# All logits before the outputs of three batches, with three transposed-z buffers and a ring for z

## What was changed

It makes the transposes, Gram matrices and logits of batches 0, 1 and 2 one after the other with no outputs between; the outputs of batch 0 stand with batch 3, and those of batches 1, 2 and 3 follow its last logits. For that there are three buffers of transposed z (batch 3 takes that of batch 0), and z itself lives in a ring of four pairs. Transposes of the first three batches, and outputs of the last three, use four banks in turn instead of two. The second half of batch 3 is loaded into the place of the folded weights, after the fold, which now comes in batch 2. GpSimd computes some row factors and takes x + xn for ten pairs instead of four; the subtraction of the weights' shift goes to ScalarE, and all of z is made by ScalarE. The first expert's rows are transposed after the last output. The order on ScalarE is changed to match and isn't shown; nor is a shorter form of the variances.

```diff
-GROUPS = ((0, 0, 4), (0, 4, 8), (0, 8, J), (1, 0, JH), (1, JH, J), (2, 0, JH), (2, JH, J), (3, 0, JH), (3, JH, J))
-
-
-Z_ON_DVE = ((0, 0), (0, 2), (0, 4))
-XN_ON_POOL = ((0, 0), (0, 1), (0, 2), (0, 3))
+GROUPS = ((0, 0, 2), (0, 2, 8), (0, 8, J), (1, 0, JH), (1, JH, J), (2, 0, JH), (2, JH, J), (3, 0, JH), (3, JH, J))
+
+
 EVERY_PAIR = tuple((b, k) for b in range(NB) for k in range(PAIRS))
-Z_ON_ACT = tuple(p for p in EVERY_PAIR if p not in Z_ON_DVE)
-XN_ON_ACT = tuple(p for p in EVERY_PAIR if p not in XN_ON_POOL)
+XN_ON_POOL = EVERY_PAIR[0:PAIRS + 2]
+XN_ON_ACT = EVERY_PAIR[PAIRS + 2:]
+
+
+RING = 4
+ZT_OF = (0, 1, 2, 0)
...
-        z = two("z", [P, J, C], stack=early)
-        xs = two("xs", [P, J, C], stack=early)
-        zT_hi, zT_lo = [], []
-        for q in range(2):
-            zT_hi.append(sb(f"zT_hi{q}", [P, KC, T], F32R, early))
-            zT_lo.append(sb(f"zT_lo{q}", [P, KC, T], F32R, early))
+        xs = [sb("xs0", [P, J, C], stack=early)]
+        z = sb("z", [P, RING, 2, C], stack=early)
+        zT_hi, zT_lo = [None] * 3, [None] * 3
+
+        def transposed(q):
+            zT_hi[q] = sb(f"zT_hi{q}", [P, KC, T], F32R, early)
+            zT_lo[q] = sb(f"zT_lo{q}", [P, KC, T], F32R, early)
+
+        transposed(1)
+        xs.append(sb("xs1", [P, J, C], stack=early))
+        transposed(2)
         xs.append(sb("xs2", [P, J, C], stack=early))
...
+        transposed(0)
+
+        with ExitStack() as folding:
+            sb("first_half", [P, JH, C], stack=folding)
+            wqkv = sb("wqkv", [P, 6, C], stack=folding)
+            nw = sb("nw", [P, C], stack=folding)
+            nb_ = sb("nb", [P, C], stack=folding)
         xs.append(sb("xs3", [P, J, C], stack=early))
...
@@ -272,10 +297,7 @@
         res_stored = [sem(f"res_stored{q}") for q in range(2)]
 
         def z_wait(engine, b, k):
-            if (b, k) in Z_ON_DVE:
-                engine.wait_ge(z_on_dve, Z_ON_DVE.index((b, k)) + 1)
-            else:
-                engine.wait_ge(z_on_act, Z_ON_ACT.index((b, k)) + 1)
+            engine.wait_ge(z_ready, pairs_before(b, k) + 1)
 
         def xr_wait(engine, b, k):
             if (b, k) in XN_ON_POOL:
@@ -296,6 +318,17 @@
         def unit_of(b, k):
             return b if b < NB - 1 else b + k // (PAIRS // 2)
 
+        def z_pair(b, k):
+            return z[:, pairs_before(b, k) % RING, :, :]
+
+        def tr_bank(b, k):
+
+            return (tr_ps + o_ps)[k % 4] if b < NB - 1 else tr_ps[k % 2]
+
+        def o_bank(b, k):
+
+            return o_ps[k % 2] if b == 0 else (tr_ps + o_ps)[k % 4]
+
         def weight_piece(q, n):
 
...
+            load_x(3, 0)
             sp.wait_ge(fold_done, 1)
-            sp.wait_ge(table_cleared, 16)
-            for n in range(2):
-                load_x(3, n)
+            load_x(3, 1)
 
             halves = (slice(0, PAIRS // 2), slice(PAIRS // 2, PAIRS))
             store(0, halves[0])
             store(0, halves[1])
 
-            sp.wait_ge(g_done, NB - 1)
+            sp.wait_ge(o_stored[0], 32)
             load_weights(0)
             store(1, halves[0])
...
+
+                pool.wait_ge(scales_ready, n + 1)
+                b, j0, j1 = GROUPS[n]
+                js = slice(j0, j1)
+                nc.gpsimd.tensor_scalar(rp1[b][:, js], rstd[b][:, 0, js], 1.0, None, ALU.add)
+                nc.gpsimd.tensor_tensor(nmr[b][:, js], nmean[b][:, js], rstd[b][:, 0, js], ALU.mult)
+                nc.gpsimd.tensor_tensor(s2[b][:, js], stds[b][:, 1, js], rstd[b][:, 0, js], ALU.mult)
+                nc.gpsimd.tensor_copy(meta[b][:, js, 0], token[:, b * J + j0:b * J + j1])
+                nc.gpsimd.tensor_copy(meta[b][:, js, 1], nmean[b][:, js])
+                nc.gpsimd.tensor_copy(meta[b][:, js, 2], rstd[b][:, 0, js]).then_inc(factors_ready, 1)
...
@@ -443,9 +472,34 @@
                         in_=meta[b][:, j, :], in_offset=None, bounds_check=E * CAP - 1,
                         oob_is_err=False).then_inc(meta_scattered, 16)
 
+            factors(0)
+            factors(1)
+            add_xn(0, 0)
+            add_xn(0, 1)
+            factors(2)
+            add_xn(0, 2)
+            add_xn(0, 3)
+            factors(3)
+            for k in range(PAIRS // 2, PAIRS):
+                add_xn(0, k)
+            add_xn(1, 0)
+            factors(4)
+            add_xn(1, 1)
+
+            pool.wait_ge(table_cleared, 16)
+            scatter_records(0)
+            factors(5)
+            factors(6)
+            scatter_records(1)
+            factors(7)
+            factors(8)
+            scatter_records(2)
+            scatter_records(3)
+            scatter_records(4)
+
             pool.wait_ge(rec_loaded, 16)
             slots = rec[:].rearrange("p (n m) -> p n m", m=META)
-            copied = [2]
+            copied = [0]
 
             passed = [0]
...
                     for c in range(KC):
-                        last = nc.tensor.transpose(tr_ps[k % 2][:, (c * 2 + u) * P:(c * 2 + u + 1) * P],
-                                                   z[b % 2][:, 2 * k + u, c * P:(c + 1) * P], ident[:])
...
@@ -553,10 +603,10 @@
                     pe.wait_ge(g_saved, b)
                 for u in range(2):
                     j = 2 * k + u
-                    mm(g_ps[:, 0:C], z[b % 2][:, j, 0:P], z[b % 2][:, j, :], start=(j == 0), stop=False)
-                    last = mm(g_ps[:, C:C + P], z[b % 2][:, j, P:C], z[b % 2][:, j, P:C], start=False, stop=(j == J - 1))
-                if k == PAIRS - 1:
-                    last.then_inc(g_done, 1)
+                    zj = z_pair(b, k)[:, u, :]
+                    mm(g_ps[:, 0:C], zj[:, 0:P], zj, start=(j == 0), stop=False)
+                    last = mm(g_ps[:, C:C + P], zj[:, P:C], zj[:, P:C], start=False, stop=(j == J - 1))
+                last.then_inc(z_read, 1)
 
             def logits(b, k):
...
             for k in range(PAIRS):
                 transposes(0, k)
                 gram(0, k)
-                if k > 0:
-                    logits(0, k - 1)
+                if k >= 2:
+                    logits(0, k - 2)
+                if k == 6:
+                    turn_rows()
 
             for k in range(PAIRS):
                 transposes(1, k)
-                if k == 0:
-                    logits(0, PAIRS - 1)
+                if k < 2:
+                    logits(0, PAIRS - 2 + k)
                 gram(1, k)
-                if k > 0:
-                    logits(1, k - 1)
-                if k == 1:
+                if k >= 2:
+                    logits(1, k - 2)
+                if k == 3:
                     chain_mirror(0)
-                    turn_rows()
+                if k == 5:
+                    prefix(0)
+
+            for k in range(PAIRS):
+                transposes(2, k)
+                if k < 2:
+                    logits(1, PAIRS - 2 + k)
+                gram(2, k)
+                if k >= 2:
+                    logits(2, k - 2)
                 if k == 2:
-                    fold()
+                    fold_A()
                 if k == 4:
-                    prefix(0)
+                    fold_B()
+                if k == 5:
+                    prefix(1)
+                if k == 6:
                     chain_t(0)
-                if k == 6:
-                    chain_m(0)
-
+
+            transposes(3, 0)
+            logits(2, PAIRS - 2)
+            logits(2, PAIRS - 1)
+            chain_m(0)
             for k in range(PAIRS):
+                if k + 1 < PAIRS:
+                    transposes(3, k + 1)
+                gram(3, k)
                 out_pair(0, k)
-                transposes(2, k)
-                if k == 0:
...
-                if k == 1:
-                    chain_mirror(1)
-                if k == 2:
-                    prefix(1)
-                if k == 3:
-                    chain_t(1)
-                if k == 5:
-                    chain_m(1)
-
-            for k in range(PAIRS):
-                out_pair(1, k)
-                transposes(3, k)
-                if k == 0:
-                    logits(2, PAIRS - 1)
                 if k > 0:
                     logits(3, k - 1)
                 if k == 1:
-                    chain_mirror(2)
+                    chain_mirror(1)
                 if k == 3:
+                    chain_t(1)
                     prefix(2)
-                    chain_t(2)
-                if k == 6:
-                    chain_m(2)
+                if k == 5:
+                    chain_m(1)
+                if k == 7:
+                    prefix(3)
 
             for k in range(PAIRS):
-                gram(3, k)
+                out_pair(1, k)
                 if k == 0:
                     logits(3, PAIRS - 1)
+                    chain_mirror(2)
+                if k == 2:
+                    chain_t(2)
                 if k == 4:
-                    prefix(3)
+                    chain_m(2)
+                if k == 5:
+                    prefix(4)
```

(240 more changed lines are left out.)

386 lines of the change are left out of this document (150 added, 236 removed).

## The computation

```
xn   = layernorm(x)
attn = xn + proj( (q k^T / sqrt(C)) v ) + proj_b,   q, k, v = layernorm(xn)*norm_w + norm_b through qkv_w, qkv_b
idx  = argmax(softmax(xn @ Wg + bg)),  gate = max(softmax(...))
pos  = rank of the token among those of its expert;  kept if pos < 512
y    = (relu(xn @ W1[idx] + b1[idx]) @ W2[idx] + b2[idx]) * gate      (kept tokens only, else 0)
out  = x + attn + y
```

## Where the time went without the edit

| | |
|---|---|
| time, median of 3 | 587.14 us (584.19 to 587.63) |
| profiled execution | 587.75 us, span 586.0 us |
| mean granted TensorE clock | 0.958 |
| busy TensorE, its weight loads | 546.1 us (93%), 506.5 us (86%) |
| busy VectorE, ScalarE, GpSimd | 382.5 us (65%), 333.5 us (57%), 351.2 us (60%) |
| chain that ended last | TensorE 77%, VectorE 7%, issue 5%, GpSimd 4%, DMA 3% |
| scatters of slot records | 64, busy 64.3 us |

### Profiler output for the unedited kernel

How to read it: one execution, slowest core, us unless ns; L and a number is a source line. 1 busy time by engine, 2 the same in 40 slices (tenths; PEclk the granted TensorE clock), 3 DMA queues, 4 the chain that set the end, 5 groups by cost and what they waited for, 6 DMA issues and landing times.

```text
span 586.0 us, 10908 instructions
## 1 busy us (share of the span) xinstructions
PE 546.1 (93%) x3609; PEld 506.5 (86%) x3609; DVE 382.5 (65%) x867; ACT 333.5 (57%) x543; POOL 351.2 (60%) x402
## 2 busy tenths in 40 slices
PE   7698999999994599999999999999999999999992
PEld 6597989999994589989989899899899898998992
DVE  5875768686653466856857757668567576685740
ACT  1355556585464085674754945847649458476450
POOL 3022074724785568778677778677677686776212
PEclk9697979999998699999999999999999999999997
DMA  7800301062124366265363561651644625626101
GB/s 259 295 0 1 145 2 74 3 216 82 67 74 156 124 218 209 65 224 182 113 223 126 168 211 43 222 188 59 213 139 125 219 75 195 209 64 216 38 28 36
DMA packets 42076, 77.76 MB, mean 133 GB/s; under 512 B 9982, under 2 KB 29966, under 8 KB 40259
## 3 DMA queue, kind: packets, MB, share of 16 engines
q1 hardware_dynamic: 30786, 54.10, 26.8%
q0 software_dynamic: 11264, 23.34, 12.5%
HBM read 62.35 MB, written 17.04 MB: 135 GB/s over the span
## 4 chain that ended last, share of the span: by engine, by line
PE 77%; DVE 7%; issue 5%; POOL 4%; DMA 3%; ACT 1%; POOLq 0%; SPq 0%; DVEq 0%; ACTq 0%
PE bank L765 10%; PE bank L766 10%; PE bank L767 10%; PE bank L747 10%; PE bank L748 10%; PE bank L749 10%; POOL slot_records L441 4%; PE bank L556 3%; PE bank L732 2%; PE bank L546 2%; PE bank L575 2%; PE bank L557 2%; DVE st L1032 1%; PE bank L574 1%; DMA xs<-in_L_attn_x 1%
## 5 line engine op out<-in xcount | busy, mean ns | idle before, releaser
L869 ACT ACTIVATE relu<-bank,b1T 128x512 f32<-128x512 f32 x128 | 88.4, 691 | 134.6 <-PE bank L749 114.6
L765 PE MATMUL bank<-w_hi,hT_hi 128*128 128x256 f32 x512 | 146.2, 286 | 0.3 <-DVE hT_lo L1214 0.3
L766 PE MATMUL bank<-w_lo,hT_hi 128*128 128x256 f32 x512 | 144.9, 283 | 0.0
L767 PE MATMUL bank<-w_hi,hT_lo 128*128 128x256 f32 x512 | 144.8, 283 | 0.0
L1214 DVE TENSOR_TENSOR hT_lo<-relu,hT_hi 128x512 fp32r<-128x512 f32 x128 | 88.3, 692 | 85.2 <-ACT hT_hi L870 83.9
L441 POOL DMA_INDIRECT slot_records<-meta,dst x64 | 64.3, 1004 | 67.4 <-DVE meta L1182 48.9
L747 PE MATMUL bank<-xnT_hi,w_hi 128*128 128x512 f32 x256 | 100.0, 391 | 1.5 <-DVE xs L1200 1.5
L748 PE MATMUL bank<-xnT_lo,w_hi 128*128 128x512 f32 x256 | 99.8, 390 | 0.0
L749 PE MATMUL bank<-xnT_hi,w_lo 128*128 128x512 f32 x256 | 99.7, 389 | 0.0
L765 PEld LDWEIGHTS bank<-w_hi,hT_hi 128*128 128x128 f32 x512 | 98.2, 192 | 0.6 <-DVE hT_lo L1214 0.5
L766 PEld LDWEIGHTS bank<-w_lo,hT_hi 128*128 128x128 f32 x512 | 98.3, 192 | 0.0
(11 more groups left out here) (151 smaller groups left out, 943.9 us busy)
## 6 DMA issues: line engine op xcount, KB each, us to landing
w<-in_L_ffn_W SPq DMA_DIRECT2D x32, 1024.0 KB, 7.6
out<-xs SPq DMA_DIRECT2D x8, 1024.0 KB, 4.1
xs<-in_L_attn_x SPq DMA_DIRECT2D x6, 1024.0 KB, 8.7
xs<-in_L_attn_x SPq DMA_DIRECT2D x4, 512.0 KB, 7.5
b2b<-in_L_ffn_b SPq DMA_DIRECT2D x16, 128.0 KB, 5.6
slot_records<-meta,dst POOLq DMA_INDIRECT x64, 2.2
xg<-in_L_attn_x,idx_x POOLq DMA_INDIRECT x64, 6.2
res<-out,idx_o POOLq DMA_INDIRECT x64
```

What stands on the lines that cost most here:

```text
L765: mm(y, hT_hi[:, n, rows], w2_hi[q][:, n, :], start=(n == 0), stop=False)
L766: mm(y, hT_hi[:, n, rows], w2_lo[q][:, n, :], start=False, stop=False)
L767: last = mm(y, hT_lo[:, n, rows], w2_hi[q][:, n, :], start=False, stop=(n == HC - 1))
L869: nc.scalar.activation(relu[n % 2][:], h_ps[n % 4][:], ACT.Relu, bias=bias)
```

## A guess before measuring

It took TensorE's own work to set the end near 182 us again, plus 3 us for VectorE; transposes and rounding put the first expert product near 189 instead of 202.68, so 587.1 - 13.5 gave about 573.5 us, range 565 to 582.

## Timing with the edit

New time over old: 0.9758, so faster.

The changed kernel takes 571.53 us (median of 4 runs, 571.08 to 572.74) against 585.87 us of the kernel before (4 runs): a ratio of 0.9758, 95% interval 0.9719 to 0.9797, or about 14 us. The forecast was 573.5 us, 565 to 582. In the later rounds of the experiments the old kernel's times lay between 579.93 and 586.77 us, with a median of 584.63 (7 runs) and 584.32 (19 runs), against which the gain is nearer 13 us. The profiled execution has a span of 570.2 us against 586.0.

What follows compares the result with a forecast made beforehand.

Steps and rivals of the forecast that it cites:

- the main mechanism: Before the experts: logits ahead of three batches of outputs, which run while the last two units (20 us) are written and read.
- The sum: Whole kernel: first expert product near 189 instead of 202.68, experts untouched; 587.1 - 13.5 gives about 573.5 us.
- The stall that the prediction feared: VectorE's in-order queue, late half of batch 3 and z's ring: 20 us lost would give about 594; slower had 0.05.
- TensorE's own work should set the end again: Before the experts: the same matmuls end near 182 us as before, with the rows ready near 182.
- The 15 us taken for the record's landing, reload and gather: After the last scatter: scatters end near 167, rows ready about 15 us later, near 182.
- The allowance of 3 us for VectorE in the first batches: First three batches: VectorE sets the pace, some 25 us each against some 20 of TensorE; 3 us allowed.
- The expert stage: From the first expert product to the end: 383 us, claimed to be untouched by the change.

## Review

### Why the prediction was right, and where it was off

The predicted 573.5 us and the measured 571.53 us agree, and so does the main mechanism. **The time fell because the records of the expert slots are finished 17.5 us earlier**: the last of 64 record scatters on GpSimd starts at 162.74 instead of 180.22, and TensorE stands 2.86 us for the first expert's rows instead of 13.4. With the last 16 scatters left out of the old kernel, and nothing else changed in its order, the time fell to 0.9808 of its own, against 0.9758 for the change: by the middle values about four fifths of the gain is the removal of this wait, though the intervals of the two ratios overlap. In that run the experts themselves took 383.2 us, as in the old kernel (383.3).

**What moved the records.** Two things had to come early, the logits of batch 2 and those of batch 3. With the logits of the last batch put back among the outputs of batch 1, and the rest of the change kept, batch 2's records still started at 119.99 us, but GpSimd then stood 12.54 us for the next ones and TensorE 9.2 us for the rows; the time was 0.9974 of the old kernel's, which no longer differs clearly from it. So of what was tried the place of the last batch's logits counts most. The records of batch 2 start 16.7 us earlier than before. About 4.2 us of that belong to the four banks for transposes, the longer lag of the logits (two pairs behind the transposes instead of one) and the smaller first load: with two banks and the old lag and loads they started at 125.98 instead of 121.73, and the changed kernel took 0.9884. The rest goes with the outputs of batch 0, which stood among the transposes of batch 2 before; this is read from the order of the work and was not undone by itself. With both parts undone, the last batch's logits and the banks, lag and loads, the kernel took 1.0028, the old time.

**The sum, term by term.** The prediction put the first scatter of batch 2 near 124 us and the last scatter of all near 167; they came at 121.73 and 162.74. It put the rows near 182 and the first expert product near 189; the rows' transposes started at 182.23, the product at 184.96. The exact account is: the last scatter 17.5 us earlier; from it to the transposes 19.5 us instead of 15.1, a loss of 4.4; from the transposes to the product 2.7 us instead of 7.3, a gain of 4.6, since two pairs of outputs no longer stand between; and the experts 1.9 us longer. 17.5 - 4.4 + 4.6 - 1.9 is 15.8, the difference of the spans, 586.0 and 570.2. That the total came within 2 us is in part luck: the first product was 4 us ahead of the forecast, and the experts gave back 1.9. The stall that the prediction feared, in VectorE's queue for the late half of batch 3, stayed small: GpSimd waited 1.10 us for that half's records.

**The step that failed** is that TensorE's own work should set the end again. The prediction had that work end near 182 as before, with 3 us added, and the rows ready by 182. The outputs ended at 179.4, and TensorE waited 2.86 us more for rows whose chain still ends last. The two limits are close, and a gain ahead of both comes through: without the four banks, the longer lag and the smaller load the first product came 4.2 us later, with about the same wait for the rows (2.8 us). Leaving the last 8 scatters out of the changed kernel did not help either (571.35 us): the reload of the table then waits in SyncE's queue for a store of outputs, and its landing takes 5.38 us instead of 3.23. What TensorE alone would allow was not isolated.

**The 15 us taken for the record's landing, reload and gather** was read from the old place of the chain, where the DMA engines had less to do, and in the new place it took 19.5. From its start to its landing the last scatter took 4.56 us instead of 2.79, with the DMA engines busy 0.58 of that time instead of 0.02; the gather took 3.93 instead of 2.75, with a share of 0.79 instead of 0.36. That the stores of outputs make the difference is read from these rows and from the other runs, where the landing took 2.13 to 2.59 us with no store under way and 4.58 with one; it was not tried by itself. The bars of the scatters themselves stayed near 1.0 us (1004 and 1006 ns). The Trainium skill says why no such bar can show it: "Perfetto Trace Analysis", section "Summary: the profiler window per engine type", has it that the bar of a DMA made on GpSimd ends with the writing of descriptors and hides the movement of data. The trace agrees: bars near 1.0 us, landings of 2.79 and 4.56 us.

**The allowance of 3 us for VectorE in the first batches** was the wrong term. VectorE does hold back the later part: the logits of batch 2 were ready 28.9 us earlier and its records only 16.7, with VectorE busy 5.50 us of 15 from 105 to 120 while its queue waited for outputs. But the sum put the quicker early part at nothing. Four banks, the longer lag and the smaller first load are worth 4.2 us at the first product. Besides, the old kernel's TensorE was idle from 16 to 21.5, while VectorE took statistics ahead of the low part of z that the first logits need, and then had a clock of 0.51 for 10.8 us; in the changed kernel, where the low part comes first, these stretches have 5.45 us of work at 1.00 and a clock of 0.84. What this is worth is open: no run brought the standstill back, the one with two banks and the old lag and loads included (5.50 us of work at 1.00).

**The expert stage was not untouched.** From the first product to the end it took 385.2 us instead of 383.3, and 384.8 to 385.4 in every other variant with the new order of the rows' transposes. In the changed kernel the granted clock is 0.50 from 185 to 190, so that the first products are 0.43 us apart, against 0.23 later on. The old kernel paid for the clock before the experts, in the transposes and two pairs of outputs after its wait (0.56 from 195 to 200). This is read from the traces and wasn't tried by itself. The Trainium skill, "TensorE: Matmul & The Clock Gate", section "What's actually happening", calls the slow clock the default that activity lifts; the trace agrees in so far as the products run at 0.50, 1.2 GHz, after TensorE stood, and 0.23 us apart from about 191 on.

### What to carry to other kernels

If an engine stands at a seam between two stages, follow the chain back to the first piece that must come early, and ask which of the engine's own work can be put behind it: here 16 pairs of outputs, some 22 us that nobody waited for, stood among logits that a serial chain of 41 us waited for. Measure what the chain is worth by leaving its pieces out before rearranging; two changed lines showed most of the gain. When a chain is moved under other work, price its DMA with the traffic that it will meet there, and look at which queue its next link stands in.

### What the runs showed of the hardware

- Record scatters from GpSimd go out one by one, mostly at 1.28 us from start to start (0.97 us and a gap of 0.30; a few bars took up to 1.64 us). From start to landing the last ones took 2.13 to 2.79 us in the four kernels with no store under way (DMA share at most 0.03) and 4.56 to 4.58 us in the two with one.
- The same early code of the old kernel was granted a clock of 0.51 in one execution and 0.78 in another from 21.5 to 32.3. Its 19 runs of the last round fall into two groups: seven took 579.93 to 581.4 us with a mean clock of 0.971 to 0.974, twelve took 583.86 to 586.77 with 0.958 to 0.965. So a single profile of it overstates or understates the early part by several us; the intervals of the ratios, about 0.003 to 0.007 to either side, hold that too.
